# Attention with twelve split key tiles, row sums added by DMA, and output and query projections moved between steps

## The chip, the cores and the metric

The kernel runs on one core of a Trainium2 chip. The core has five engines, each with an in-order queue of its own: TensorE (PE in the rows; PEld is its weight load), VectorE (DVE), ScalarE (ACT), GpSimd (POOL) and SyncE (SP, which issues DMA). They meet at semaphores. DMA transfers run on 16 DMA engines. The metric is the device time of one launch in microseconds, as the median of several executions.

## The reference

Two pre-norm layers work on 2048 tokens of width 256. Layer 0 is a time-mixing recurrence and a feed-forward with low-rank experts; layer 1 is softmax attention with 16 heads and a feed-forward with eight routed experts. The change is in the attention of layer 1 alone, which is here without its weight format:

```python
q = x @ wq + bq;  k = x @ wk + bk;  v = x @ wv + bv          # 2048 tokens, 16 heads of 128
scores = jnp.einsum('bqhd,bkhd->bhqk', q, k) / jnp.sqrt(jnp.float32(HEAD_DIM))
attn = jax.nn.softmax(scores, axis=-1)
out = jnp.einsum('bhqk,bkhd->bqhd', attn, v).reshape(B, S, NUM_HEADS * HEAD_DIM)
return out @ wo + bo                                         # added to x
```

All is float32. The kernel makes a float32 product either as one plain product of float32 operands, or as a split product: each operand is a high part in a rounded format (fp32r) and the rest as a low part, and three passes (high by high, high by low, low by high) are added up in PSUM (function `three`, lines 881 to 883).

## The kernel before

The attention (function `attention`, line 1482) takes 64 blocks u, each one head by 512 queries (u // 4 is the head). A block has four chunks c of four key tiles of 128 keys. The program is a loop over steps s = 4u + c, the same loop on every engine, and each engine issues its part of a step in the order of the code. Scores stand with keys on partitions and queries along the row, so the row sums and maxima of the softmax run across partitions.

In step s TensorE makes the scores of chunk s (`score`, four split tiles into the four banks of `psum_s`). ScalarE copies them out in two halves into `prob` (`keep`, line 1847). VectorE takes the running maximum of the four banks (`largest`, lines 1937 and 1940), and only then may the next score product write a bank. At the first step of the next block TensorE turns the maxima (`turn_top`, line 1752), VectorE reduces them (`row_max`, line 1948), and TensorE spreads them over the partitions (`spread_top`, line 1760). Five steps behind its scores, a chunk is shifted by its maximum on VectorE (`shift`, line 1929, two halves), goes through exp on ScalarE (line 1853, two halves), and two of its four tiles are split: the high part by ScalarE (`split_hi`, line 1861, between the first exp and the second keep), the low part by GpSimd (`split_lo`, line 2079). Six steps behind, TensorE weighs the values (`weigh`): two plain products (line 1772), then two split ones.

GpSimd also adds all probabilities of a block into `acc2` (`add_up`, lines 2103, 2108, 2112) and folds them into `acc` (line 2117). VectorE turns `acc` in squares of 32 and reduces it (`sum_groups`, lines 1954 and 1958); SP sends the partial sums through DRAM (`move_sums`, lines 1673 and 1678), and VectorE inverts them (`invert_sums`). The output product of a block is made in two halves of 256 queries (`project_out`), and VectorE adds each to `x_tok` with the inverse sum as scale (`add`, line 1983).

The projections of q (one product per block, for the next block), of k (in the last block of each head, for the next head) and of v (eight jobs in blocks 0, 1 and 2 of every eight, for the next two heads) share two PSUM banks (`psum_w`) with the turned maxima and the output halves. The `jobs` table numbers them in order; a job may write its bank when the job two before it has been read (`claim`, against `w_free`).

Before the change, VectorE's order in a step is: shift, (low part of the output, step 2), shift, two maxima, (row maxima, step 0), two maxima, and then the step's other work: the second output addition in step 0, q's low half in step 1, the sums in step 2, inversion and first output addition in step 3, and what k and v jobs need. For the last block, where GpSimd does other work, VectorE adds the probabilities itself (`last_sums`, line 2012), all behind the last chunk.

## Time and profile before

| | |
|---|---|
| median of 3 runs | 2695.83 us (2695.45 to 2697.96) |
| the profiled execution | 2695.6 us, its span 2693.8 us |
| TensorE busy | 2562.2 us, 95% of the span |
| VectorE busy | 2153.8 us, 80% |
| ScalarE busy | 1669.6 us, 62% |
| GpSimd busy | 2180.4 us, 81% |
| granted TensorE clock, mean | 0.988 |
| attention, first score product to the end of its block of code | 490.9 to 2470.3 us |

The span is cut into stages by the program: time mixing and the first feed-forward up to 490 us, attention up to 2470 us, routed experts behind. A group of the page is one line, engine and operation; "idle before" is the time that the engine stood still ahead of such instructions, with what released it. TensorE's busy time counts overlapping passes once. A plain float32 product appears as two records, and the starts of the following records tell more of its cost than its own duration.

### The profile page before, as it was taken

The page shows a single profiled execution, that of the slowest core. Times are in us where ns is not written, and L with a number is a line of the kernel's source. Part 1 is how long each engine was busy: PE and PEld are TensorE (multiplying, and loading weights), DVE is VectorE, ACT ScalarE, POOL GpSimd, SP SyncE. Part 2 cuts the span into 40 slices and gives each one's busy share as a digit, 9 for nine tenths or more (in the row PEclk, how much of TensorE's full clock was granted, in tenths as well). Part 3 has the DMA queues.
Part 4 walks back from the last instruction along what each step waited for, and adds up shares of the span by engine and source line. Part 5 has one row for each costly group of instructions (what it writes and reads, how often), then busy time and mean ns, then how long its engine had stood idle before and what let it go on. Part 6 is the DMA issues. An engine that isn't in the chain of part 4 may idle for free. (4 is left out here: it accounts for less than half of the span.)

```text
span 2693.8 us, 32626 instructions
## 1 busy us (share of the span) xinstructions
PE 2562.2 (95%) x10837; PEld 1849.5 (69%) x10837; DVE 2153.8 (80%) x3080; ACT 1669.6 (62%) x1914; POOL 2180.4 (81%) x1109
## 2 busy tenths in 40 slices
PE   7986999799999999999999999999999999996998
PEld 2333776677777777777777777776777777764877
DVE  5767676588888888888888888888888888887365
ACT  2234232477767777776777677767767777775165
POOL 2543899299989998998899899889989998997466
PEclk9998999999999999999999999999999999998999
DMA  2002565100000000000000000000000000003721
GB/s 72 0 0 67 162 175 172 34 13 5 9 19 3 13 5 17 5 10 5 17 13 1 21 5 9 5 17 5 9 21 1 13 5 9 1 5 68 250 71 56
DMA packets 122488, 93.73 MB, mean 35 GB/s; under 512 B 55423, under 2 KB 110962, under 8 KB 122067
## 3 DMA queue, kind: packets, MB, share of 16 engines
q1 hardware_dynamic: 119346, 84.43, 11.1%
q0 software_dynamic: 2976, 7.22, 0.8%
q8 instruction: 89, 1.46, 0.2%
q14 instruction: 77, 0.62, 0.1%
HBM read 64.95 MB, written 27.56 MB: 34 GB/s over the span
## 5 line engine op out<-in xcount | busy, mean ns | idle before, releaser
L1940 DVE TENSOR_TENSOR at_top<-at_psum_s,at_top 128x512 f32<-128x512 f32 x960 | 662.0, 690 | 190.1 <-ACT at_prob L1847 166.9
L1847 ACT ACTIVATE at_prob<-at_psum_s 128x1024 f32<-128x1024 f32 x512 | 521.4, 1018 | 347.4 <-PE at_psum_s L883 347.4
L2079 POOL TENSOR_TENSOR at_p_lo<-at_prob,at_p_hi 128x1024 fp32r<-128x1024 f32 x256 | 616.3, 2408 | 4.7 <-PE at_psum_o L883 3.5
L1853 ACT ACTIVATE at_prob<-at_prob 128x1024 f32<-128x1024 f32 x512 | 538.5, 1052 | 109.0 <-DVE at_prob L1929 107.7
L1929 DVE TENSOR_TENSOR at_prob<-at_prob,at_psum_m 128x1024 f32<-128x1024 f32 x512 | 604.0, 1211 | 0.0
L2108 POOL TENSOR_TENSOR at_acc<-at_acc,at_prob 128x1024 f32<-128x1024 f32 x189 | 453.3, 2398 | 82.7 <-ACT at_prob L1853 71.1
L1772 PE MATMUL at_psum_o<-at_prob,at_v 128*128 128x512 f32 x1024 | 483.1, 594 | 7.6 <-issue 3.7
L2112 POOL TENSOR_TENSOR at_acc<-at_acc,at_prob 128x1024 f32<-128x1024 f32 x189 | 454.8, 2406 | 0.0
L881 PE MATMUL at_psum_s<-at_q_hi,sw_gate_up_hi 128*128 128x512 f32 x1024 | 402.6, 393 | 5.4 <-DVE sw_gate_up_lo L1921 5.4
L882 PE MATMUL at_psum_s<-at_q_lo,sw_gate_up_hi 128*128 128x512 f32 x1024 | 401.5, 392 | 0.0
L883 PE MATMUL at_psum_s<-at_q_hi,sw_gate_up_lo 128*128 128x512 f32 x1024 | 400.3, 391 | 0.0
L881 PE MATMUL at_psum_o<-at_p_hi,at_v_hi 128*128 128x512 f32 x512 | 294.1, 574 | 2.3 <-POOL at_p_lo L2079 2.1
L1772 PEld LDWEIGHTS at_psum_o<-at_prob,at_v 128*128 128x128 f32 x1024 | 188.6, 189 | 151.6 <-issue 124.2
L1861 ACT ACTIVATE at_p_hi<-at_prob 128x1024 fp32r<-128x1024 f32 x256 | 271.3, 1060 | 8.3
L2103 POOL TENSOR_TENSOR at_acc<-at_prob 128x1024 f32<-128x1024 f32 x63 | 151.4, 2403 | 122.8 <-ACT at_prob L1853 122.6
L881 PEld LDWEIGHTS at_psum_s<-at_q_hi,sw_gate_up_hi 128*128 128x128 f32 x1024 | 193.1, 189 | 43.1 <-DVE sw_gate_up_lo L1921 6.4
L883 PEld LDWEIGHTS at_psum_s<-at_q_hi,sw_gate_up_lo 128*128 128x128 f32 x1024 | 192.9, 188 | 42.9
L882 PEld LDWEIGHTS at_psum_s<-at_q_lo,sw_gate_up_hi 128*128 128x128 f32 x1024 | 193.1, 189 | 35.7
L883 PE MATMUL at_psum_o<-at_p_hi,at_v_lo 128*128 128x512 f32 x512 | 202.2, 395 | 0.0
L882 PE MATMUL at_psum_o<-at_p_lo,at_v_hi 128*128 128x512 f32 x512 | 199.7, 390 | 0.0
L881 PEld LDWEIGHTS at_psum_o<-at_p_hi,at_v_hi 128*128 128x128 f32 x512 | 96.6, 189 | 87.5 <-issue 51.5
L882 PEld LDWEIGHTS at_psum_o<-at_p_lo,at_v_hi 128*128 128x128 f32 x512 | 96.9, 189 | 62.7 <-issue 51.5
(348 smaller groups left out, 4602.9 us busy)
## 6 DMA issues: line engine op xcount, KB each, us to landing
ef_gate_up<-in_ef_gate_up SPq DMA_DIRECT2D x8, 1024.0 KB, 13.3
at_wq_split<-lf_pieces SPq DMA_DIRECT2D x8, 512.0 KB, 2.9
at_wk_split<-lf_pieces SPq DMA_DIRECT2D x8, 512.0 KB, 3.4
at_wv_split<-lf_pieces SPq DMA_DIRECT2D x8, 512.0 KB, 3.0
at_wo_split<-lf_pieces SPq DMA_DIRECT2D x8, 512.0 KB, 3.7
at_sum_rows<-at_group_sums SPq DMA_DIRECT2D x256, 2.0 KB, 1.5
ef_down<-in_ef_down SPq DMA_DIRECT2D x8, 512.0 KB, 12.6
ef_rows_in<-ef_zeros SPq DMA_DIRECT2D x23, 128.5 KB, 6.8
```

The source lines that it names most:

```text
L881: nc.tensor.matmul(out, a_hi, b_hi, start=start, stop=False, **kw)
L882: nc.tensor.matmul(out, a_hi, b_lo, start=False, stop=False, **kw)
L883: return nc.tensor.matmul(out, a_lo, b_hi, start=False, stop=stop, **kw)
L1772: nc.tensor.matmul(psum_o[:], v[:, plain_at[kt], half], prob[u % 2][:, kt, :], start=(c == 0 and t == PAIRED[c]), stop=False)
L1847: nc.scalar.activation(pair(u, c, half), psum_s[:, 2 * half:2 * half + 2, :], ACT.Copy).then_inc(kept, 1)
L1853: nc.scalar.activation(part, part, ACT.Exp, scale=SCALE).then_inc(exp_done, 1)
L1861: nc.scalar.activation(p_hi[:, at:at + PAIRED[c], :], prob[u % 2][:, c * KPC:c * KPC + PAIRED[c], :], ACT.Copy).then_inc(p_hi_ready, 1)
L1929: nc.vector.tensor_tensor(part, part, psum_m[:].unsqueeze(1).to_broadcast([P, 2, BT]), ALU.subtract).then_inc(shifted, 1)
L1940: nc.vector.tensor_tensor(top[:, u % 2, :], psum_s[:, t, :], top[:, u % 2, :], ALU.max).then_inc(maxed, 1)
L2079: nc.gpsimd.tensor_tensor(p_lo[:, at, :], part, p_hi[:, at, :].bitcast(F32), ALU.subtract).then_inc(p_lo_ready, 1)
L2108: nc.gpsimd.tensor_tensor(acc2[:], acc2[:], pair(u, c, 0), ALU.add).then_inc(summed, 1)
L2112: nc.gpsimd.tensor_tensor(acc2[:], acc2[:], pair(u, c, 1), ALU.add).then_inc(summed, 1)
```

## The change

The attention's step loop gets a third split tile per chunk, other row sums, and another order:

- Three of four tiles of a chunk are split (`PAIRED` = 3, twelve of sixteen key tiles). Their parts lie in a ring of five (`PAIR_RING`), so a chunk's split runs as two tiles and one, or as three single ones where the ring wraps. The values are stored to match: the first job of two tiles is split whole, the second half split and half plain.
- `prob` is a ring of seven chunks in place of two whole blocks.
- The row sums are no longer added by GpSimd's arithmetic. SP copies the first chunk's two halves into `sums`, and GpSimd issues two accumulating DMAs for each later chunk. GpSimd folds `sums` to one tile in two additions, one block later.
- The sums' transpose and reduction on VectorE stand in step 3 between the shifts and the maxima; the transposed tile lies in the idle half of `top`.
- q is projected in step 2 ("the third step") in place of step 1. Both output halves are made in step 1 of the block three later, the first ahead of the value product, the second behind it; both additions and the inversion follow on VectorE in the same step.
- For the last block VectorE's additions are spread over the steps, and TensorE turns the sums (`turn_last_sums`) in place of the way through DRAM.

```diff
+    CHUNK_RING, PAIRED, PAIR_RING = 7, 3, 5
+    def pieces(n):
+        at = PAIRED * n % PAIR_RING
+        return ((0, 2), (2, 1)) if at + 2 <= PAIR_RING else ((0, 1), (1, 1), (2, 1))
...
+    def outputs(u, c):
+        if u == U + 1 and c < 2:
+            return (c,)
+        return (0, 1) if c == 1 and 3 <= u <= U else ()
...
-        if c == 1 and u + 1 < U:
+        if c == 2 and u + 1 < U:
             job(("q", *divmod(u + 1, NB)))
...
+            def wait_sums(eng, u, c, half):
+                if c == 0:
+                    eng.wait_ge(sums_begun[half], 16 * (u + 1))
+                else:
+                    eng.wait_ge(sums_added[half], 16 * (u * (CH - 1) + c))
...
+                    def begin_sums(u):
+                        for half in range(2):
+                            sp.wait_ge(exp_done, 2 * u * CH + half + 1)
+                            if u >= 1:
+                                sp.wait_ge(folded, 2 * u - 1 + half)
+                            sp.dma_start(sums_half(half), pair(u, 0, half)).then_inc(sums_begun[half], 16)
...
+                        for t in range(PAIRED):
+                            pe.wait_ge(p_lo_ready, PAIRED * n + t + 1)
...
+                    def turn_last_sums():
+                        key = ("sum", U - 1)
+                        claim(key)
+                        pe.wait_ge(folded, 2 * (U - 1) + 1)
+                        for t in range(TPB):
+                            last = nc.tensor.transpose(bank(key)[:, bass.ts(t, P)], acc[:, bass.ts(t, P)], ident[:])
...
+                        for half in outputs(u, c):
+                            if half == 0 or u == U + 1:
+                                project_out(u - 3, half)
                         if 0 <= pu < U:
                             weigh(pu, pc)
                         if c == 0 and 1 <= u <= U:
                             spread_top(u - 1)
...
+                        for half in outputs(u, c):
+                            if half == 1 and u <= U:
+                                project_out(u - 3, half)
...
-                        if u >= 2 and half == 0:
-                            act.wait_ge(pv_done, (u - 2) * CH + c + 1)
-                            act.wait_ge(summed, ((u - 2) * CH + c + 1) * 2)
+                        old = u * CH + c - CHUNK_RING
+                        if old >= 0:
+                            if half == 0:
+                                act.wait_ge(pairs_weighed, PAIRED * (old + 1))
+                            wait_sums(act, *divmod(old, CH), half)
...
+                        if c == 3 and 2 <= u < U + 1:
+                            sum_groups(u - 2)
                         if u < U:
                             largest(u, c, 0)
...
-                        if c == 2 and 2 <= u < U + 2:
-                            sum_groups(u - 2)
-                        if c == 3 and 2 <= u < U + 2:
-                            invert_sums(u - 2)
-                            add(u - 2, 0)
-                        if c == 0 and 3 <= u < U + 3:
+                        if c == 1 and 3 <= u < U + 2:
+                            invert_sums(u - 3)
+                            add(u - 3, 0)
                             add(u - 3, 1)
...
-                        if s == U * CH + SUB:
-                            last_sums()
+                        if s == U * CH + 3:
+                            last_sums(0)
+                        if 1 <= s - U * CH - 2 < CH:
+                            last_sums(s - U * CH - 2)
...
-                    def add_up(u, c):
...
-                            nc.gpsimd.tensor_tensor(acc2[:], acc2[:], pair(u, c, 0), ALU.add).then_inc(summed, 1)
...
+                    def add_half(u, c, half):
+                        pool.wait_ge(exp_done, 2 * (u * CH + c) + half + 1)
+                        wait_sums(pool, u, c - 1, half)
+                        pool.dma_start(sums_half(half), pair(u, c, half), accum_op=ALU.add
+                                       ).then_inc(sums_added[half], 16)
+
+                    def fold(u):
+                        for half in range(2):
+                            wait_sums(pool, u, CH - 1, half)
+                        nc.gpsimd.tensor_tensor(sums_half(1), sums_half(0), sums_half(1), ALU.add).then_inc(folded, 1)
...
+                        nc.gpsimd.tensor_tensor(acc[:], sums[:, 2, :], sums[:, 3, :], ALU.add).then_inc(folded, 1)
...
+                            for half in range(2):
+                                if ec >= 1 and eu < U - 1 and half == 1:
+                                    add_half(eu, ec, 0)
+                                for t, count in pieces(s - SUB):
+                                    if (t >= 2) == half:
+                                        split_lo(eu, ec, t, count)
+                        if ec == 0 and 1 <= eu < U:
+                            fold(eu - 1)
+                        if ec >= 1 and 0 <= eu < U - 1:
+                            add_half(eu, ec, 1)
```

## Rows read from the trace of the kernel before

**Rows 1.** The page, part 1: busy time, share and instructions of each engine.

```profile
PE 2562.2 (95%) x10837; PEld 1849.5 (69%) x10837; DVE 2153.8 (80%) x3080; ACT 1669.6 (62%) x1914; POOL 2180.4 (81%) x1109
```

**Rows 2.** Windows, eight blocks: length, busy (instructions) by engine, clock, DMA share, GB/s.

```profile
1338.90:1366.00 27.10, 27.10 (x117) 19.85 (x116) 24.29 (x34) 19.77 (x21) 24.75 (x12) 1.00 0.02 1
1366.00:1394.00 28.00, 27.24 (x116) 19.67 (x115) 24.96 (x35) 20.90 (x23) 27.27 (x13) 1.00 0.05 11
...
1484.70:1519.60 34.90, 34.37 (x176) 26.87 (x175) 28.56 (x42) 22.06 (x24) 27.82 (x13) 1.00 0.01 1
...
1548.10:1580.70 32.60, 32.60 (x140) 24.36 (x139) 28.49 (x41) 24.56 (x28) 30.06 (x14) 1.00 0.01 1
sum 241.80, PE 239.75 PEld 178.86 DVE 210.76 ACT 174.81 POOL 219.05; mean PE 29.97 PEld 22.36 DVE 26.35 ACT 21.85 POOL 27.38
```

**Rows 3.** Timeline, weighing of one chunk: start, length, engine, line, operation.

```profile
1406.65 1.88 PE L1772 MATMUL at_psum_o<-at_prob,at_v 128*128 128x512 f32 x4
...
1408.60 0.39 PE L882 MATMUL at_psum_o<-at_p_lo,at_v_hi 128*128 128x512 f32 x1
...
1409.75 0.39 PE L881 MATMUL at_psum_s<-at_q_hi,sw_gate_up_hi 128*128 128x512 f32 x1
```

**Rows 4.** Timeline of VectorE in a plain block (steps 1, 2, 3, 0).

```profile
1375.41 2.34 DVE L1929 TENSOR_TENSOR at_prob<-at_prob,at_psum_m 128x1024 f32<-128x1024 f32 x2
...
1381.64 0.75 DVE L1921 SCALAR_TENSOR_TENSOR at_q_lo<-at_psum_w,at_cols,at_q_hi 128x512 fp32r<-128x512 f32 x1
1382.31 1.21 DVE L1929 TENSOR_TENSOR at_prob<-at_prob,at_psum_m 128x1024 f32<-128x1024 f32 x1
...
1388.68 0.70 DVE L1954 STREAM_TRANSPOSE at_acc_turned<-at_acc 128x512 f32<-128x512 f32 x1
...
1390.02 2.34 DVE L1929 TENSOR_TENSOR at_prob<-at_prob,at_psum_m 128x1024 f32<-128x1024 f32 x2
...
1394.36 1.42 DVE L1940 TENSOR_TENSOR at_top<-at_psum_s,at_top 128x512 f32<-128x512 f32 x2 [0.68 <-ACT at_prob L1847]
...
1396.97 2.34 DVE L1929 TENSOR_TENSOR at_prob<-at_prob,at_psum_m 128x1024 f32<-128x1024 f32 x2
...
1402.69 0.88 DVE L1983 SCALAR_TENSOR_TENSOR x_tok<-at_psum_w,at_rsum,x_tok 128x256 f32<-128x256 f32 x2
1403.48 1.21 DVE L1929 TENSOR_TENSOR at_prob<-at_prob,at_psum_m 128x1024 f32<-128x1024 f32 x1
```

**Rows 5.** Timeline of TensorE, the spread of the row maxima in that block.

```profile
1373.21 0.65 PE L1760 MATMUL at_psum_m<-ident,at_row_top 128*128 128x128 f32 x4 [0.76 <-DVE at_row_top L1948]
```

**Rows 6.** Groups by line: count, busy us, mean ns, idle before and releaser.

```profile
L2079 POOL TENSOR_TENSOR at_p_lo<-at_prob,at_p_hi 128x1024 fp32r<-128x1024 f32 x256 | 616.3, 2408 | 4.7 <-PE at_psum_o L883 3.5 <-ACT at_p_hi L1861 1.1
...
L2117 POOL TENSOR_TENSOR at_acc<-at_acc 128x512 f32<-128x512 f32 x63 | 81.1, 1287 | 4.9
...
L1868 ACT ACTIVATE at_oT_hi<-at_psum_o 128x512 fp32r<-128x512 f32 x64 | 38.3, 598 | 29.9 <-PE at_psum_o L883 29.9
```

**Rows 7.** DMA queues (packets, MB, share) and issues (count, KB, us to landing).

```profile
q0 software_dynamic: 2976, 7.22, 0.8%
...
at_wq_split<-lf_pieces SPq DMA_DIRECT2D x8, 512.0 KB, 2.9
...
at_wo_split<-lf_pieces SPq DMA_DIRECT2D x8, 512.0 KB, 3.7
...
ef_before<-ef_tokens,ef_row_ids POOLq DMA_INDIRECT x23, 2.9
...
ef_rows_in<-ef_x_norm,ef_slot POOLq DMA_INDIRECT x16, 5.1
```

**Rows 8.** Line 2704, GpSimd's scatters: shortest, median and longest ns.

```profile
L2704 POOL DMA_INDIRECT out_dram<-ef_result,ef_row_ids x23: 999/2912/2919, 2576.0 to 2687.5; - x23
```

**Rows 9.** Timeline of TensorE at the end of attention.

```profile
2462.42 0.55 PE L881 MATMUL at_psum_w<-at_wo_hi,at_oT_hi 128*128 128x256 f32 x1 [10.06 <-issue]
```

**Rows 10.** Line 2012, VectorE's last additions: shortest, median and longest ns.

```profile
L2012 DVE TENSOR_TENSOR at_top<-at_top,at_prob x6: 1224/1852/3180, 2448.5 to 2458.6; 128x1024 f32<-128x1024 f32 x6
```

More of the change, by code:

```diff
@@ L1537, in attention @@
             job(("k", u // NB + 1, c))
-        if c == 3 and 2 <= u < U + 2:
-            job(("out", u - 2, 0))
-        if c == 0 and 3 <= u < U + 3:
-            job(("out", u - 3, 1))
+        for half in outputs(u, c):
+            job(("out", u - 3, half))
+        if (u, c) == (U + 1, 2):
+            job(("sum", U - 1))
+        if s >= LAST_OUT:
+            job(("out", U - 1, s - LAST_OUT))
         g, pairs = values(s)
@@ L1594, in attention @@
             v_hi, v_lo = (sb(f"at_v_{part}", [P, len(split_at), 2 * HD], F32R) for part in ("hi", "lo"))
[L1595 to L1597 removed]
+            p_hi, p_lo = (sb(f"at_p_{part}", [P, PAIR_RING, BT], F32R) for part in ("hi", "lo"))
+            prob = sb("at_prob", [P, CHUNK_RING, KPC, BT])
             top = sb("at_top", [P, 2, BT])
             row_top = sb("at_row_top", [P, KPC])
[L1600 removed]
+            ones = top[:, 0, 0:P]
+            sums = sb("at_sums", [P, KPC, BT])
             acc = sb("at_acc", [P, BT])
+            bo = acc[:, 0:D]
+            group_sums = sb("at_group_sums", [P, KPC * TPB])
+            token_sums = sb("at_token_sums", [P, KPC * TPB])
             oT_hi, oT_lo = sb("at_oT_hi", [P, BT], F32R), sb("at_oT_lo", [P, BT], F32R)
             rsum = sb("at_rsum", [P, 2, TPB])
[L1604 to L1606 removed]
             psum_s = ps("at_psum_s", [P, KPC, BT])
@@ L1630, in attention @@
             paired_jobs = [n for n in range(KT // 2) if 2 * n in split_at]
-            halves = {key: n for n, key in enumerate(k for k in jobs if k[0] in "qk")}
-            first_rows = prob[1][:, 0:2, :].rearrange("p a n -> p (a n)").rearrange("p (j d) -> p j d", j=TPB)
+            halves = {key: n for n, key in enumerate(k for k in jobs if k[0] in "qk" or k[0] == "v" and k[2] in paired_jobs)}
+            first_rows = prob[:, 4, 0:2, :].rearrange("p a n -> p (a n)").rearrange("p (j d) -> p j d", j=TPB)
             first_psum = [psum_o[:], psum_m[:]]
@@ L1794, in _ @@
                     pe.wait_ge(bo_steps, 1)
-                    nc.tensor.matmul(psum_o[:, 0:D], ones[:], v_bias[:], start=True, stop=True).then_inc(bo_steps, 1)
+                    nc.tensor.matmul(psum_o[:, 0:D], ones, v_bias[:], start=True, stop=True).then_inc(bo_steps, 1)
                     project(0, 0, 0)
@@ L1821, in _ @@
                             spread_top(u - 1)
-                        if c == 3 and 2 <= u < U + 2 and u != U:
-                            project_out(u - 2, 0)
-                        if c == 0 and 3 <= u < U + 3 and u != U + 1:
-                            project_out(u - 3, 1)
+                        for half in outputs(u, c):
+                            if half == 1 and u <= U:
+                                project_out(u - 3, half)
+                        if (u, c) == (U + 1, 2):
+                            turn_last_sums()
+                        if s >= LAST_OUT:
+                            project_out(U - 1, s - LAST_OUT)
                         g, pairs = values(s)
@@ L1966, in invert_sums, with invert_last_sums @@
                         dve.wait_ge(row_sums, 4 * u + 3)
+                        nc.vector.reciprocal(rsum[:, u % 2, :], rsum[:, u % 2, :]).then_inc(row_sums, 1)
+                    def invert_last_sums():
+                        key, u = ("sum", U - 1), U - 1
+                        dve.wait_ge(w_ready, jobs[key] + 1)
+                        nc.vector.tensor_reduce(rsum[:, u % 2, :], bank(key).rearrange("p (t k) -> p t k", t=TPB), AX.X,
+                                                ALU.add).then_inc(w_free, 1)
+                        dve.wait_ge(w_free, jobs[key] + 1)
                         nc.vector.reciprocal(rsum[:, u % 2, :], rsum[:, u % 2, :]).then_inc(row_sums, 1)
@@ L1990, in take_v @@
                         paired, plain, psum = v_tiles(key)
+                        if paired:
+                            dve.wait_ge(hi_ready, halves[key] + 1)
                         if plain:
@@ L2119, in _ @@
-                    nc.gpsimd.memset(ones[:], 1.0).then_inc(bo_steps, 1)
+                    def add_half(u, c, half):
[4 more added lines that the diff above has]
+                    def fold(u):
+                        for half in range(2):
+                            wait_sums(pool, u, CH - 1, half)
+                        nc.gpsimd.tensor_tensor(sums_half(1), sums_half(0), sums_half(1), ALU.add).then_inc(folded, 1)
+                        pool.wait_ge(folded, 2 * u + 1)
+                        if u >= 1:
+                            pool.wait_ge(row_sums, 4 * (u - 1) + 1)
+                        nc.gpsimd.tensor_tensor(acc[:], sums[:, 2, :], sums[:, 3, :], ALU.add).then_inc(folded, 1)
```

214 lines of the change are left out of this document (96 added, 118 removed).

## The prediction

> **What bounds the kernel now.** I read the page's busy shares first: TensorE is busy for 95% of the span, VectorE and GpSimd for 80% and 81%, ScalarE for 62% [rows 1]. No engine but TensorE is near the end by its sum, but shares are averages, so I cut the attention stage into its 64 blocks (one head by 512 queries) at the first score product of each. Eight blocks in a row repeat to a tenth of a microsecond: together 241.8 us, of which TensorE 239.75, all at a granted clock of 1.00 [rows 2]. Two kinds matter. In a block that carries projections of the next head (32.60 us, 34.90 us) TensorE is the bound. A plain block takes 27.10 us when it follows a heavy one and 28.00 us when it follows a plain one; there TensorE works 27.24 and stands still for 0.76 ahead of the spread of the row maxima, waiting for VectorE [rows 2, 5].
>
> What VectorE does in a plain block is a loop with ScalarE: the first shift, then on ScalarE exp, high split and the second keep, then the last two maxima. VectorE's steps there last 6.90, 7.71, 6.95 and 6.51 us, which is the whole 28.07 [rows 4]. The bare loop, from the shift at 1396.97 to the end of the last maximum at 1402.69, is about 5.7 us; the rest of each step is what VectorE does behind it. GpSimd is full too: eleven passes of 2.41 and one of 1.29 make 27.8 us a block [rows 6].
>
> **The change part by part.**
>
> *The third split tile.* A chunk of four key tiles is weighed by two plain products and two split ones. From the first plain product at 1406.65 to the next score product at 1409.75 are 3.10 us, and the last five split passes go at (1409.75 - 1408.60)/5 = 0.23 each [rows 3]. A split tile is three passes, 0.69; a plain one is (3.10 - 6 x 0.23)/2 = 0.86. One plain tile becomes split: -0.17 us a chunk, -0.68 a block, and on TensorE this is the path itself. Over 256 chunks that is -43.5 us.
>
> ScalarE pays one more split of 512 columns a chunk, 0.60 like its other 512-column copies [rows 6], behind the second exp, off the loop. It is covered: ScalarE works 20.90 of a plain block's 28.00 us [rows 2], and with four more splits 23.3 of some 27; it runs while VectorE has its last maxima and next shift to do. I allow 0.1 us, in steps with nothing behind the maxima. Without that cover it would be 256 x 0.6 = 154 us. For a chunk in five the first two tiles are split singly, which is 0.14 more. The odd v jobs are now half split, half plain, so ScalarE and VectorE take them in turn: about 0.4 us for four jobs in eight blocks.
>
> *Work moved on VectorE.* The sums' transpose and reduction, 1.34 us [rows 4], go from behind the maxima of step 2 to between the shifts and the maxima of step 3, where VectorE idles 0.68 before the last two maxima [rows 4]. Both additions and the inversion meet in step 1 (2 x 0.79 + 0.40), q's low half goes to step 2 (0.67 from its start at 1381.64 to the next shift). The loop of a plain block becomes 5.7 (step 0), 5.7 + 1.98, 6.37 + 0.67, 5.76 + 1.34 - 0.68, and the 0.1 above: 27.0 us, against TensorE's 27.1 - 0.7 = 26.4. So the two of eight blocks that VectorE bounds lose about 1.0 each (28.0 to 27.0) and the other six 0.68.
>
> Something comes back in the blocks with v jobs: at step 1 the first of two v products needs the bank of the first output half, which VectorE frees only behind its maxima, inversion and one addition. I take 0.6 us per eight blocks for it (0 to 1.5). Per eight blocks: -6 x 0.68 - 2 x 1.0 + 0.6 = -5.5, and for 64 blocks -43 us. Putting one output half ahead of the value product has no other cost: its 0.7 us is moved, not added. The weight loads on SP's queue wait one to two steps longer for their jobs and are still needed two steps later; SP also waits for the two folds now, with the sums' stores and those loads queued behind, two steps ahead of their use. I cost all this at nothing; a late load would cost its own 2 to 4 us once per head.
>
> *Sums by DMA.* GpSimd loses seven passes of 2.41 a block. It keeps split-low (2.41 + 1.29 a chunk: 14.8), folds with 2.41 + 1.29, and issues six accumulating transfers of 512 KB a block; SP issues two plain copies. No row shows an accumulating transfer. Its issue on GpSimd is bounded by indirect ones: the scatters into the output take 1.0 us at the shortest and 2.91 at the median [rows 8]. I take 1.0, because the long ones stand beside a VectorE operation with both inputs in SBUF, and the attention's steady operations read one input from PSUM. GpSimd then has 18.5 + 6 x 1.0 = 24.5 us a block, under 27.0; it becomes the bound of plain blocks from 1.4 us an issue on.
>
> The Trainium skill ("SBUF — State Buffer", Who interferes with whom) says that a VectorE instruction with two SBUF inputs contends with GpSimd's reads; the spread of the additions in the last sums, 1.2 to 3.2 us beside GpSimd, agrees [rows 10]. By that rule the cheap issue is the right end.
>
> Landing, X: an indirect transfer of 128 KB lands 2.9 us after its issue (gather), 5.1 in the burst of scatters. Software-queue packets moved 7.22 MB in 0.8% of 16 engines' span, 20.9 KB a microsecond per engine: 0.4 us for 128 KB and 1.6 for 512 KB, or 3.1 if the destination is read as well [rows 7]. So X is at least 2.9 - 0.4 + 1.6 = 4.1 and at most 5.1 - 0.4 + 3.1 = 7.8; I take 2.9 - 0.4 + 3.1 = 5.6, nearest to the unhurried gather.
>
> The Trainium skill ("Collectives: The Full Stack", The bandwidth ceiling) gives two source reads, not the addition, as what halves an adding transfer. No run here shows it; by that rule 5.6 rather than 4.1 holds, which brings the first rival nearer.
>
> Each block has a chain: first fold 2.4, the copy that begins the next sums 3.3 (512 KB copies land in 2.9 to 3.7 [rows 7]), three additions in order, then the fold again: 5.7 + 3X. With 5.6 it is 22.5 us and hides under any block; GpSimd, which waits in order and has split-low queued behind, then never waits long. Up to X = 7.1 it stays under 27.0.
>
> *The end.* Behind the last value product TensorE waits 10.06 us, for VectorE adds up the last block's sums in seven additions in a row [rows 9]; the sums' DMA trip follows. Now the additions are spread over three steps and the turn is made by TensorE. The additions are as many and still lie beside GpSimd, so I take 4 us (0 to 9).
>
> **Sum:** -43 - 4 = -47 us on the profiled execution's 2695.6 (span 2693.8, and 1.8 around it; the median of the runs is 2695.83): **2649 us**. Bounds: the blocks give -29 if the v blocks return 1.5 and the two plain ones save only 0.5, and -58 if nothing returns and those two fall to TensorE's 26.4; the end 0 to -9. That is -29 to -67, 2629 to 2667.
>
> **The rivals.**
>
> *The additions' chain becomes the clock (slower).* Place: GpSimd waits for the previous addition of the same half, with split-low behind it in order, and TensorE's value product behind that; ScalarE's keep waits for the sums of the chunk seven back. Price: 5.7 + 3X a block. Against the present mean of 30.2 it decides from X = 8.2 on. At X = 9 a block is 32.7, 2.5 more than now: 64 x 2.5 = 160, 2855 us. For it: nothing shows how fast an engine adds, and 7.8 is near. Against it: the transfer engines are nearly idle in this stage (a share of 0.01 to 0.05 in the blocks shown [rows 2]). The same end comes if an issue costs 2.91: GpSimd has 36 us a block, some 370 us more. 18% together.
>
> *The gain is half taken back (a wait replaces the wait).* X of 7.1 to 8.0, or issues of 1.4 to 2.0, stretch the plain blocks by 1 to 2 us and leave the heavy ones; or VectorE's loop, full at 27.0, slips in the v blocks. Three of eight blocks at +1.3 give 8 x 3.9 = 31 back: 2680 us. 16%.
>
> *Nothing is gained:* both together, 2690 to 2701. 6%.
>
> **How the numbers follow.** 58% for 2629 to 2667, 16% for 2667 to 2690, 6% for 2690 to 2701, 18% for above, 2% for below. The likeliest is 2649. The range 2629 to 2700 holds 80%. A measurement tells 0.2%, 5.4 us, from no change: faster 0.76, same 0.06, slower 0.18.
>
> **What would show it.** Right: the eight blocks make 236 to 237 us in place of 241.8; a chunk's weighing takes 2.93; the two plain blocks fall to about 27.0; GpSimd's accumulating issues last about 1 us, and the fold never waits more than a microsecond for a transfer. Wrong: GpSimd's fold or additions idle behind DMA, ScalarE's keep released by DMA, or TensorE's split products released by split-low in most chunks. A gain without the weighing at 2.93 would also be wrong.

## The result, and the profile after

The changed kernel takes 2699.73 us (median of 20 runs, 2698.07 to 2705.04), the kernel before 2695.68 (20 runs): a ratio of 1.0019, with an interval of 1.0013 to 1.0025. So it is 4 us slower where 47 us less were forecast. The profiled execution took 2705.04 us, its span is 2703.3; it is 5.3 us above the median. Against the profiled execution of the kernel before it starts attention 3.4 us later, in stages that the change leaves alone.

The page's busy shares, answering to [rows 1]:

```profile
PE 2548.2 (94%) x11097; PEld 1895.7 (70%) x11097; DVE 2146.6 (79%) x3110; ACT 1851.9 (69%) x2253; POOL 1944.7 (72%) x1416
```

GpSimd has lost 236 us of work, as intended; ScalarE has gained 182. TensorE has lost only 14, not 43, and its share fell. Part of its waiting counts as busy: the record of a pass lasts 0.39 us, while passes in a row start 0.23 apart, so that a wait shows some 0.16 shorter than it is. In e8 below, where it hardly waits, TensorE's busy time is 2519.8, 42 less than before. The same eight blocks as in [rows 2], windows with the same columns (length, then busy time of PE, PEld, DVE, ACT and POOL, granted clock, DMA share, GB/s):

```profile
1340.00:1367.30 27.30, 26.49 (x119) 20.41 (x117) 24.52 (x36) 23.07 (x28) 22.32 (x18) 1.00 0.70 152
1367.30:1395.00 27.70, 26.85 (x119) 20.30 (x119) 24.95 (x36) 23.76 (x28) 23.61 (x18) 1.00 0.72 152
...
1422.60:1455.90 33.30, 32.54 (x143) 24.94 (x144) 28.18 (x40) 26.47 (x31) 24.29 (x17) 1.00 0.70 147
1455.90:1485.20 29.30, 29.30 (x144) 23.46 (x143) 26.34 (x38) 24.88 (x30) 23.54 (x18) 1.00 0.72 153
1485.20:1520.40 35.20, 33.78 (x180) 27.75 (x179) 28.54 (x44) 25.95 (x33) 23.62 (x18) 1.00 0.57 121
...
sum 242.50, PE 236.30 PEld 183.92 DVE 210.69 ACT 197.61 POOL 188.55; mean PE 29.54 PEld 22.99 DVE 26.34 ACT 24.70 POOL 23.57
```

Eight blocks take 242.5 us where 236 to 237 were forecast. TensorE now stands still for 6.2 of them (242.50 - 236.30); before it was 2.05 [rows 2]. The plain block after a heavy one takes 27.30 instead of 27.10, the second plain one 27.70 instead of 28.00, a block with k jobs 33.30 instead of 32.60, the one with most v jobs 35.20 instead of 34.90. Only the block at 1455.90, where TensorE never waits, has about the forecast 0.68 less (29.26 between first score products, 29.92 before).

The weighing itself did what was forecast. Timeline of TensorE, one chunk, answering to [rows 3]:

```profile
1385.38 1.02 PE L1809 MATMUL at_psum_o<-at_prob,at_v 128*128 128x512 f32 x2
...
1388.10 0.40 PE L883 MATMUL at_psum_o<-at_p_hi,at_v_lo 128*128 128x512 f32 x1
1388.33 0.39 PE L881 MATMUL at_psum_s<-at_q_hi,sw_gate_up_hi 128*128 128x512 f32 x1
```

From 1385.38 to the next score product are 2.95 us (forecast 2.93, before 3.10). The waits say where it went (engine, line and what it waited for; us in total, times, longest; 600 to 2350 us of the span):

```profile
POOL at_p_lo L2144 <- DMA at_sums<-at_prob: 87.1, 42, 3.3
DVE at_top L1990 <- ACT at_prob L1895: 67.3, 92, 1.3
DVE at_q_lo L1969 <- ACT at_q_hi L1884: 54.9, 58, 1.5
PE at_psum_s L881 <- DVE at_top L1990: 23.4, 29, 0.9
DVE sw_gate_up_lo L1969 <- ACT sw_gate_up_hi L1884: 21.9, 29, 0.8
PEld at_psum_w L881 <- DVE sw_gate_up_lo L1969: 17.0, 14, 1.5
PEld at_psum_w L881 <- DVE x_tok L2041: 11.2, 7, 1.6
```

TensorE waits in three places, each time for VectorE: 29 times at the first score of a block for the maxima, 14 times in the k blocks for the bank that k's low half frees, 7 times in the v blocks for the bank that the first output half's addition frees. And VectorE waits for ScalarE: 58 times for q's high copy, 0.95 us on the mean. The timelines of ScalarE and of VectorE around one such wait:

```profile
1387.56 1.05 ACT L1901 ACTIVATE at_prob<-at_prob 128x1024 f32<-128x1024 f32 x1
1388.65 0.63 ACT L1908 ACTIVATE at_p_hi<-at_prob 128x512 fp32r<-128x512 f32 x1
1389.18 0.67 ACT L1884 ACTIVATE at_q_hi<-at_psum_w,at_cols 128x512 fp32r<-128x512 f32 x1
...
1387.70 1.42 DVE L1990 TENSOR_TENSOR at_top<-at_psum_s,at_top 128x512 f32<-128x512 f32 x2 [0.17 <-ACT at_prob L1895]
1389.89 0.75 DVE L1969 SCALAR_TENSOR_TENSOR at_q_lo<-at_psum_w,at_cols,at_q_hi 128x512 fp32r<-128x512 f32 x1 [0.77 <-ACT at_q_hi L1884]
1390.55 2.34 DVE L1977 TENSOR_TENSOR at_prob<-at_prob,at_psum_m 128x1024 f32<-128x1024 f32 x2
```

Behind the second exp ScalarE first makes the third tile's high split (1388.65), then q's high copy. VectorE has only its last two maxima to do meanwhile (1387.70 to 1389.12) and stands still until 1389.89, with the next shift queued behind. GpSimd's first row puts 42 idle stretches, up to 3.3 us long, down to the accumulating transfers; e4 prices them.

### The profile page after: what moved, and what is told of

The parts are those of the page before. It is cut to its first block and busy times, and to the rows that moved or that the text cites. A ratio compares the mean times of both kernels' runs of the same rounds, so it can differ in the third digit from the quotient of the medians.

```text
span 2703.3 us, 34964 instructions
## 1 busy us (share of the span) xinstructions
PE 2548.2 (94%) x11097; PEld 1895.7 (70%) x11097; DVE 2146.6 (79%) x3110; ACT 1851.9 (69%) x2253; POOL 1944.7 (72%) x1416
## 5 line engine op out<-in xcount | busy, mean ns | idle before, releaser
L2144 POOL TENSOR_TENSOR at_p_lo<-at_prob,at_p_hi 128x512 fp32r<-128x512 f32 (+1 forms) x563 | 1012.3, 1803 | 423.0 <-issue 225.1
L1908 ACT ACTIVATE at_p_hi<-at_prob 128x512 fp32r<-128x512 f32 (+1 forms) x563 | 438.3, 787 | 43.0 <-PE at_psum_o L883 16.5
L881 PE MATMUL at_psum_s<-at_q_hi,sw_gate_up_hi 128*128 128x512 f32 x1024 | 411.8, 402 | 32.1 <-DVE at_top L1990 27.2
L881 PE MATMUL at_psum_o<-at_p_hi,at_v_hi 128*128 128x512 f32 x768 | 407.8, 531 | 8.3 <-POOL at_p_lo L2144 8.3
L2166 POOL DMA_DIRECT2D at_sums<-at_prob x378 | 373.4, 988 | 14.2 <-DMA at_sums<-at_prob 8.7
L883 PE MATMUL at_psum_o<-at_p_hi,at_v_lo 128*128 128x512 f32 x768 | 304.9, 397 | 0.0
L882 PE MATMUL at_psum_o<-at_p_lo,at_v_hi 128*128 128x512 f32 x768 | 302.8, 394 | 0.0
L1809 PE MATMUL at_psum_o<-at_prob,at_v 128*128 128x512 f32 x512 | 263.8, 597 | 5.8 <-DVE at_oT_lo L2029 4.7
L882 PEld LDWEIGHTS at_psum_o<-at_p_lo,at_v_hi 128*128 128x128 f32 x768 | 146.1, 190 | 84.3 <-issue 61.8
L883 PEld LDWEIGHTS at_psum_o<-at_p_hi,at_v_lo 128*128 128x128 f32 x768 | 145.4, 189 | 33.7
L2172 POOL TENSOR_TENSOR at_sums<-at_sums 128x1024 f32<-128x1024 f32 x63 | 151.5, 2405 | 16.9 <-DMA at_sums<-at_prob 16.8
```

The source lines that it names most:

```text
L881: nc.tensor.matmul(out, a_hi, b_hi, start=start, stop=False, **kw)
L882: nc.tensor.matmul(out, a_hi, b_lo, start=False, stop=False, **kw)
L883: return nc.tensor.matmul(out, a_lo, b_hi, start=False, stop=stop, **kw)
L1809: nc.tensor.matmul(psum_o[:], v[:, plain_at[kt], half], prob[:, n % CHUNK_RING, t, :], start=(c == 0 and t == PAIRED), stop=False)
L1908: nc.scalar.activation(p_hi[:, pair_slots(n, t, count), :], prob[:, n % CHUNK_RING, t:t + count, :], ACT.Copy).then_inc(p_hi_ready, count)
L2144: nc.gpsimd.tensor_tensor(p_lo[:, at, :], prob[:, n % CHUNK_RING, t:t + count, :], p_hi[:, at, :].bitcast(F32), ALU.subtract).then_inc(p_l ...
```

## The experiments

Theory A: the third split is not covered, because q's, k's and v's high copies stand behind it on ScalarE and VectorE's loop stands behind those. Rivals: B, VectorE's own new order; C, the accumulating transfers; D, the end. Ratios are to the kernel before, with 95% intervals; each was taken against runs of the kernel before beside it (medians 2694.6 to 2696.0). The last column is the length of the same eight blocks.

| kernel | median us | ratio | eight blocks |
|---|---|---|---|
| before | 2695.68 | 1 | 241.8 |
| changed | 2699.73 | 1.0019 (1.0013 to 1.0025) | 242.5 |
| e1, q and k ahead of the third split | 2667.22 | 0.9895 (0.9880 to 0.9909) | 238.5 |
| e2, sums behind the maxima | 2751.25 | 1.0216 (1.0202 to 1.0229) | 249.1 |
| e3, two split tiles | 2682.10 | 0.9954 (0.9940 to 0.9968) | 241.1 |
| e4, no accumulating transfers | 2692.73 | 0.9991 (0.9983 to 1.0000) | 242.5 |
| e5, e1 + second keep first | 2640.68 | 0.9803 (0.9790 to 0.9816) | 235.1 |
| e6, e1 + other end | 2664.54 | 0.9888 (0.9873 to 0.9903) | 238.4 |
| e7, e1 + v jobs moved | 2659.14 | 0.9869 (0.9851 to 0.9888) | 236.9 |
| e8, e5 + e6 + e7 | 2632.19 | 0.9772 (0.9758 to 0.9785) | 234.0 |
| e9, changed + second keep first | 2667.68 | 0.9902 (0.9887 to 0.9917) | 238.5 |
| e10, e8 with two split tiles | 2665.12 | 0.9887 (0.9872 to 0.9902) | 239.1 |
| e11, before + second keep first | 2684.70 | 0.9961 (0.9947 to 0.9975) | 241.2 |

**e1** turns one order on ScalarE.

```diff
                             exp(eu, ec, half)
                             for t, count in pieces(s - SUB):
-                                if (t >= 2) == half:
+                                if half == 0 and t < 2:
                                     split_hi(eu, ec, t, count)
...
                             project_hi(1, u // NB + 1, c)
+                        if 0 <= eu < U:
+                            split_hi(eu, ec, 2, 1)
```

> The changed kernel with one order turned on ScalarE: the high copies of q and k stand ahead of the third tile's high split instead of behind it. Theory A (the third split was not covered: VectorE waits for q's and k's high copy behind it, 0.95 us 58 times and 0.75 us 29 times, and then frees banks and maxima late): VectorE's waits for at_q_hi and sw_gate_up_hi nearly vanish, plain blocks fall from 27.65 towards 27.0 and the blocks with k jobs from 33.27 towards 32.5; 20 to 30 us less than the changed kernel, 2670 to 2680. Theory B (VectorE's new order costs it: the sums' transpose and reduction stand ahead of the maxima of step 3, both additions ahead of the next shift in step 1): the waits for q's copy go, but the waits of TensorE's step-0 score for the maxima stay; under 10 us less, 2690 or more.

Measured: 2667.22 us, 32.5 less than the changed kernel, a little more than theory A's 20 to 30. The windows of the second plain block and of a block with k jobs, and the sum:

```profile
1350.60:1377.60 27.00, 26.84 (x118) 20.22 (x119) 24.89 (x36) 23.58 (x28) 23.51 (x18) 1.00 0.71 152
...
1404.60:1437.20 32.60, 32.52 (x143) 24.91 (x144) 29.04 (x41) 26.17 (x32) 24.45 (x17) 1.00 0.73 153
...
sum 238.50, PE 236.17 PEld 183.89 DVE 210.81 ACT 195.63 POOL 188.60; mean PE 29.52 PEld 22.99 DVE 26.35 ACT 24.45 POOL 23.57
```

27.00 and 32.60 as theory A said; 4.0 us per eight blocks, 32 in all, is the whole difference. The wait for q's copy is 0.1 us a block, as in the kernel before. Theory B is out as the main cause, for VectorE's order is unchanged in e1. Timeline of ScalarE in e1: q's copy now ends at 1372.48, as VectorE ends its maxima (1372.41), and the third split lies behind it, where nobody waits for it yet.

```profile
1371.80 0.68 ACT L1884 ACTIVATE at_q_hi<-at_psum_w,at_cols 128x512 fp32r<-128x512 f32 x1
1372.37 0.63 ACT L1908 ACTIVATE at_p_hi<-at_prob 128x512 fp32r<-128x512 f32 x1
```

**e2** moves the sums' transpose and reduction.

```diff
-                        if c == 3 and 2 <= u < U + 1:
-                            sum_groups(u - 2)
                         if u < U:
                             largest(u, c, 0)
...
                             largest(u, c, 1)
+                        if c == 3 and 2 <= u < U + 1:
+                            sum_groups(u - 2)
```

> The changed kernel with the sums' transpose and reduction (1.34 us) behind the maxima of step 3 instead of ahead of them. Theory B: TensorE's wait for the maxima at the first score of a plain block, about 1.0 us 29 times, goes; about 25 us less, 2675. Theory A: VectorE's loop is as long as before, only the next step's shift is 1.34 later in place of the maxima; within 8 us of the changed kernel's 2700, and TensorE's stall moves to the spread of the maxima or to the score of step 1.

Measured: 2751.25, 51.5 us more than the changed kernel; neither theory had that. The three plain blocks and the one with the last v jobs make 111.4 us (26.7, 28.4, 28.3, 28.0), in the changed kernel 111.5: there the wait only changed its place, as theory A said. The loss is in the blocks with k jobs, 36.2 us instead of 33.2 or 33.3. Timelines of VectorE in the step ahead of such a block and of TensorE at the second output half in it, and then windows (length, PE busy, granted clock, DMA share, GB/s):

```profile
1440.63 1.42 DVE L1990 TENSOR_TENSOR at_top<-at_psum_s,at_top 128x512 f32<-128x512 f32 x2 [0.77 <-ACT at_prob L1895]
...
1457.94 0.39 PE L881 MATMUL at_psum_w<-at_wo_hi,at_oT_hi 128*128 128x256 f32 x1 [1.86 <-DVE sw_gate_up_lo L1969]
```

```profile
1457.00:1459.00 2.00, 1.06 (x8) 1.00 0.11 21
1459.00:1461.00 2.00, 2.00 (x6) 0.53 0.00 0
1461.00:1463.00 2.00, 2.00 (x7) 0.62 0.00 0
1463.00:1465.00 2.00, 2.00 (x11) 1.00 0.97 389
```

VectorE idles 0.77 us ahead of its last two maxima, time that the sums had filled, makes the sums behind them and enters the k block later. TensorE's wait for the bank has grown from 0.8 to 1.9 us on the mean (10.9 and 26.5 us in 14 waits). Behind the wait shown the clock is granted at 0.53 and 0.62, close to the lower of its two levels (1.2 instead of 2.4 GHz): the next twelve score passes take 4.34 us instead of 2.73. The same slow passes stand behind each of these 14 waits. So of the 51 us some 16 are the longer wait and some 23 the clock; the rest is not traced here.

**e3** goes back to two split tiles: `PAIRED, PAIR_RING = 2, 4`, and `pieces` gives `((0, 2),)`.

> The changed kernel with two split tiles a chunk (ring of four) instead of three; all else as changed. If TensorE's work were what counts everywhere, weighing goes back to 3.10 us a chunk: 43 us more, 2743. Theory A: with the third split goes the work that stands ahead of q's and k's copies on ScalarE, so that some 25 us of waits go with it: 2715 to 2725. If VectorE's order alone sets the time (theory B in its strong form), nothing is lost: 2700 to 2705.

Measured: 2682.10, below all three forecasts. With q behind the third split, the third tile costs 17.6 us (2682.10 to 2699.73); with q ahead of it, it gains 14.9 (2682.10 to 2667.22), a third of the forecast 43; e5 and e10 show what held the rest. And the rest of the change, without the third tile, is 12 us better than the kernel before (0.9954): its plain blocks take 27.10, TensorE's own work.

**e4** leaves the additions out.

```diff
-                    eng.wait_ge(sums_added[half], 16 * (u * (CH - 1) + c))
+                    eng.wait_ge(sums_begun[half], 16 * (u + 1))
...
                                 if ec >= 1 and eu < U - 1 and half == 1:
-                                    add_half(eu, ec, 0)
...
-                            add_half(eu, ec, 1)
...
-                        nc.gpsimd.tensor_tensor(acc[:], sums[:, 2, :], sums[:, 3, :], ALU.add).then_inc(folded, 1)
+                        nc.gpsimd.tensor_scalar(acc[:], sums[:, 2, :], 1.0, None, ALU.add).then_inc(folded, 1)
```

> The changed kernel without the six accumulating transfers of a block: the row sums hold the first chunk alone, plus 1.0 so that they can be inverted, so the output is not the reference's. Theory C (the transfers or GpSimd's issues and waits for them hold the loop): 15 us or more less, 2685 or lower. Theories A and B: the transfers are hidden; 0 to 8 us less, all of it at the end, where the fold of block 62 no longer waits 3.94 us.

Measured: 2692.73, 7.0 us less, and none of it in the blocks:

```profile
sum 242.50, PE 236.20 PEld 183.95 DVE 210.81 ACT 197.73 POOL 150.61; mean PE 29.53 PEld 22.99 DVE 26.35 ACT 24.72 POOL 18.83
```

The same 242.50 with 38 us less on GpSimd and a DMA share near 0.13 instead of 0.70. From the first score of the last block to the end of the span it is 301.2 us instead of 310.5. Theory C is out for the blocks; the transfers cost something at the end alone, 9.3 us in this pair of executions.

**e5** puts the second keep ahead of the first high split, on top of e1.

```diff
-                        for half in range(2):
-                            if u < U:
-                                keep(u, c, half)
...
+                        if u < U:
+                            keep(u, c, 0)
+                        if 0 <= eu < U:
+                            exp(eu, ec, 0)
+                        if u < U:
+                            keep(u, c, 1)
+                        if 0 <= eu < U:
+                            for t, count in pieces(s - SUB):
+                                if t < 2:
+                                    split_hi(eu, ec, t, count)
+                            exp(eu, ec, 1)
```

> e1 with one more order turned on ScalarE: the second copy of the scores (keep) stands ahead of the high split of the first two tiles. Theory A (what is left between e1 and the forecast is VectorE's loop through ScalarE: shift, exp, split, second keep, maxima): the split's 1.06 us leaves the loop, VectorE's waits for ScalarE's keep nearly vanish, plain blocks fall from 26.98 to TensorE's 26.4, the banks in the k and v blocks come free earlier (32.6 to 32.0, 35.2 to 34.4); 20 to 29 us less than e1, 2638 to 2647. Rival: the high split comes 1 us later, GpSimd's low split and TensorE's split products with it; then TensorE waits for at_p_lo in most chunks and nothing is gained, 2665 to 2690.

Measured: 2640.68. The second plain block and the sum:

```profile
1337.80:1364.20 26.40, 26.40 (x119) 20.62 (x118) 24.93 (x35) 22.91 (x28) 23.46 (x18) 1.00 0.75 158
...
sum 235.10, PE 234.32 PEld 185.31 DVE 211.00 ACT 191.28 POOL 188.49; mean PE 29.29 PEld 23.16 DVE 26.38 ACT 23.91 POOL 23.56
```

Plain blocks stand at TensorE's 26.40, TensorE's idle time is down to 0.8 us, and TensorE's busy time is 234.3, the forecast 239.75 - 8 x 0.68. The rival's price, a later split, does not show. The blocks with k jobs fall from 32.6 to 32.1, the heaviest with v jobs from 35.3 to 34.6.

**e6** turns the end.

```diff
-                        if ec == 0 and 1 <= eu < U:
+                        if 1 <= eu < U and ec == (eu == U - 1):
                             fold(eu - 1)
...
-                        if c == 3 and 2 <= u < U + 1:
-                            sum_groups(u - 2)
+                        if c == 3 and 2 <= u < U or (u, c) == (U + 1, 0):
+                            sum_groups(min(u, U) - 2)
...
-                        if s == U * CH + 3:
+                        if s == U * CH + 4:
                             last_sums(0)
+                            last_sums(1)
-                        if 1 <= s - U * CH - 2 < CH:
+                        if 2 <= s - U * CH - 2 < CH:
                             last_sums(s - U * CH - 2)
```

> e1 with the order of the end turned: GpSimd folds block 62's sums behind the low splits of the last block's second chunk instead of its first, and VectorE's transpose and reduction of these sums and the first two additions of the last block stand behind the last chunk's shifts. Theory D (the end lost some 11 us against the forecast because the last shift stands behind a fold that waits for accumulating transfers): the last value product comes 7 us earlier; 4 to 8 us less than e1, 2659 to 2663. Rival: the last block's seven additions only move behind the last value product, as they stood in the kernel before, and TensorE waits for them: within 2 us of e1.

Measured: 2664.54, 2.7 us less than e1, with intervals that overlap; between the two forecasts. TensorE's turn of the last sums in e6, and where the next stage's first operation starts on GpSimd, in e1 and in e6:

```profile
2433.08 1.09 PE L1824 MATMUL at_psum_w<-ident,at_acc 128*128 128x128 f32 x4 [8.37 <-DVE at_acc L2079]
```

```profile
2444.40 0.31 POOL L2354 MEMSET ef_zeros<- 128x256 f32 x1 [3.32 <-POOLq L1686]
```

```profile
2439.84 0.31 POOL L2355 MEMSET ef_zeros<- 128x256 f32 x1 [3.86 <-POOLq L1686]
```

The rival was right about the sums: they only moved behind the last value product, and the turn starts where it did (2433.53 in e1). The next stage still starts 4.6 us earlier in this execution. In e1 GpSimd ends its split of the shared expert's weights at 2441.1, behind VectorE's last addition at 2439.5; in e6 it ends at 2436.0, ahead of it. So in these two executions it was GpSimd's late end, not the sums, that held the next stage. Part of that is the transfers' own. Without them, in e4, the next stage starts 0.31 us behind GpSimd's last operation, in e1 3.32:

```profile
2468.11 0.31 POOL L2348 MEMSET ef_zeros<- 128x256 f32 x1 [0.31 <-POOLq L1686]
```

Line 1686 opens the block of attention's code. What fills the 3.0 us is not shown; in e4, without GpSimd's transfers, they are gone.

**e7** moves the v jobs.

```diff
-    V_JOBS = ((0,), (1,), (2,), (3, 4), (5,), (6,), (7,))
+    V_JOBS = ((0,), (1, 2), (3, 4), (), (5,), (6,), (7,))
```

> e1 with the v jobs of the next heads placed so that none stands in a step with the two output halves: (0) (1,2) (3,4) () (5) (6) (7) instead of (0) (1) (2) (3,4) (5) (6) (7). If the wait of the first v product for the bank of the first output half (1.55 us, 7 times) is a loss of its own, these blocks fall from 35.2 to about 33.9: 7 x 1.3 = 9 us less, 2658. If VectorE's step there is too long anyway, the wait moves to the next score product: within 3 us of e1.

Measured: 2659.14, 8.1 us less than e1, with intervals that just touch; the blocks decide. Of the two blocks that carry most of these jobs, one rises from 29.2 to 30.7 us and the other falls from 35.3 to 32.2: 1.6 per eight blocks, so the bank wait was a loss of its own.

**e8** is e1 with all three.

> e1 with all three edits of e5, e6 and e7. If their gains are independent: 2667 - 25 - 6 - 9 = 2627. If e5 alone cures the bank waits that e7 moves: 2635 to 2640.

Measured: 2632.19, the fastest version, 62 us below the kernel before; it lies between its two forecasts, 5 short of the independent sum.

```profile
sum 234.00, PE 234.00 PEld 185.13 DVE 211.03 ACT 191.43 POOL 188.63; mean PE 29.25 PEld 23.14 DVE 26.38 ACT 23.93 POOL 23.58
```

In these eight blocks no wait of TensorE shows.

**e9** is e5's order without e1's: in e5's lines the third tile's `split_hi(eu, ec, 2, 1)` stands right behind `exp(eu, ec, 1)`.

> The changed kernel with e5's order alone: the second keep ahead of the high split of the first two tiles, and the third tile's high split still ahead of the high copies of q, k and v. Theory A as it stands now (the third split's place costs only because VectorE's loop is full; with 1 us of slack a step the wait of 0.95 for q's copy falls into it): within 6 us of e5, 2641 to 2647. Rival (the place itself costs, slack or not): most of the 32 us that e1 gained are missing, 2660 to 2672.

Measured: 2667.68, 27 us above e5: the forecast from theory A missed, and the time is the rival's. Windows of the second plain block and of one with k jobs, and the waits:

```profile
1348.00:1374.80 26.80, 26.80 (x119) 20.22 (x119) 24.87 (x36) 23.07 (x28) 23.44 (x18) 1.00 0.72 153
...
1401.60:1434.90 33.30, 32.55 (x144) 24.95 (x144) 28.09 (x40) 26.05 (x31) 24.41 (x18) 1.00 0.74 152
```

```profile
DVE at_q_lo L1973 <- ACT at_q_hi L1884: 62.4, 59, 1.7
DVE sw_gate_up_lo L1973 <- ACT sw_gate_up_hi L1884: 36.4, 28, 1.8
PEld at_psum_w L881 <- DVE sw_gate_up_lo L1973: 16.6, 14, 1.2
```

In the plain blocks the slack does take up the wait, all but 0.1 to 0.4 us of it (26.4 in e5). In the k blocks it does not: 33.3 against 32.1, and two such blocks in eight make 2.4 of the 3.4 us. For these the rival was right. There k's low half frees the bank that the second output half needs in the same step, so TensorE stands directly behind the copy; no slack in the loop reaches that. So theory A had to be mended by these rows: the third split's place costs at two places of different kind, a full loop in the plain blocks and a bank chain in the k blocks. No run changes one of the two alone.

**e10** is e8 with e3's edit, **e11** the kernel before with e5's (its one `split_hi(eu, ec)` behind `keep(u, c, 1)`).

> e8 with two split tiles a chunk instead of three, with the same orders. In e8 TensorE is nowhere late in the blocks shown, so the third tile's 0.17 us a chunk should all count: 2632 + 43 = 2675. If a part of it is still hidden behind other waits: 2650 to 2668.

> The kernel before, with the second keep ahead of the high split, and nothing else. Theory A: VectorE's loop sets two plain blocks in eight there too and makes the score wait in the blocks with v jobs; 2 x 1.0 + 0.7 + 0.7 = 3.4 us less per eight blocks, 27 us in all, 2668. Rival: GpSimd, with 27.8 us of work a block, becomes the bound of the plain blocks at once: 2680 to 2690.

e10: 2665.12, 33 us above e8: not the forecast 43, but inside the second forecast. The eight blocks give 239.1 against 234.0, 5.1 of the forecast 5.4; but from the first block to the last it is 35.9 us, for not all blocks gain alike, and the end is 2.5 us shorter without the third tile. With the waits gone, the third tile is worth three quarters of its price. e11: 2684.70, 11 us less than the kernel before instead of 27: the rival's time. A plain block of e11, with GpSimd busy for 27.36 of 27.90 us:

```profile
1387.90:1415.80 27.90, 27.33 (x117) 19.81 (x115) 24.99 (x36) 20.30 (x22) 27.36 (x13) 1.00 0.08 20
```

TensorE's one wait in it, 0.57 us, is for GpSimd's low split. In the kernel before, GpSimd was the next bound right behind VectorE's loop. With the sums by DMA and two split tiles the plain blocks of e3 and e10 take 27.1; those kernels have another order on VectorE as well, so that the part of the sums alone is not separated.

## Why the prediction was wrong, step by step

**The step that failed** is the one on ScalarE: "It is covered", with 0.1 us allowed in steps with nothing behind the maxima. The sum compared ScalarE's busy time with the block's length, 23.3 in 27, and looked at the steps without q, k or v. In the steps with them the copy of q or k stands behind the split in ScalarE's order. In the block shown above, 2.29 us pass from the start of the second exp to the end of q's copy (1387.56 to 1389.85); VectorE begins its last maxima 0.14 later and has 1.42 to do. The 0.73 left over is nearly the whole of the 0.77 that it waits. In place of the 0.1 allowed, a step with q costs a wait of 0.95 on the mean, and e1 gives the order its price: 32 of the 41.6 us by which the blocks missed.

**"No other cost"** for the output half ahead of the value product was wrong in the k blocks: the other half stands two jobs behind k in the same step and waits for k's bank, 1.2 us 14 times in the changed kernel (the weight load's wait), and most of what e9 loses against e5. The failed step feeds this wait too: with k's copy ahead of the split (e1) 0.5 of the 1.2 are left. In the v blocks the allowance (0.6 per eight blocks, 0 to 1.5) was too small: the wait was 1.6, and e7 got 8 us for it.

**VectorE's loop at 27.0** in plain blocks came out, 27.00 in e1, where the split is out of its way, and 27.70 in the changed kernel; but its terms did not, so the sum is right in part by luck. From shift to shift the steps 0 to 3 of e1 take 5.73, 8.21, 6.64 and 6.44 us, where the sum had 5.7, 7.68, 7.04 and 6.42. Step 1 is 0.5 longer, for VectorE waits there for the second keep:

```profile
1363.15 1.42 DVE L1992 TENSOR_TENSOR at_top<-at_psum_s,at_top 128x512 f32<-128x512 f32 x2 [1.14 <-ACT at_prob L1895]
```

Step 2 is 0.4 shorter. And the loop bound more blocks than the two that were charged for it. In e1 eight blocks still take 238.5 against the forecast 236.3, most of it in the k blocks: 32.6, where a TensorE that bounds them alone would have 31.9. e5, which takes the first split out of the loop, brings them to 32.1 and the plain ones to TensorE's 26.40. The sums' place ahead of the maxima was sound: behind them (e2) the plain blocks gain nothing and the k blocks lose 2.9 us.

**The weighing** was right: 2.95 a chunk, and TensorE's work in eight blocks is 234.0 in e8 (239.75 - 8 x 0.68 = 234.3).

**Sums by DMA** were right in their prices and hidden in the blocks, but not free of waits. Groups of the page, and its rows on issue to landing, answering to [rows 7, 8]:

```profile
L2166 POOL DMA_DIRECT2D at_sums<-at_prob x378 | 373.4, 988 | 14.2 <-DMA at_sums<-at_prob 8.7
...
L2172 POOL TENSOR_TENSOR at_sums<-at_sums 128x1024 f32<-128x1024 f32 x63 | 151.5, 2405 | 16.9 <-DMA at_sums<-at_prob 16.8
...
at_sums<-at_prob POOLq DMA_DIRECT2D x378, 512.0 KB, 5.3
at_sums<-at_prob SPq DMA_DIRECT2D x126, 512.0 KB, 2.9
```

An issue takes 0.99 us (1.0 taken), a landing 5.3 (5.6 taken). That GpSimd "never waits long" was wrong: 42 times a low split of its starts late behind a transfer, by up to 3.3 us, and the fold waits up to 1.5, where the forecast allowed 1. e4, without the additions, has the same eight blocks, so these waits cost nothing there. The Trainium skill ("Collectives: The Full Stack", The bandwidth ceiling) says of ReduceScatter that it is the add's two source reads that make it slower than a copy, and not the adding. The 5.3 beside the 2.9 of the plain copy of the same size would fit that; but the two go through different queues, and no run here separates the causes.

**The end** was forecast at -4 and is +7.5 us (310.5 from the last block's first score to the end of the span, 303.0 before). Timelines of GpSimd, VectorE and TensorE there:

```profile
2443.87 2.34 POOL L2172 TENSOR_TENSOR at_sums<-at_sums 128x1024 f32<-128x1024 f32 x1 [3.94 <-DMA at_sums<-at_prob]
...
2447.51 10.24 POOL L2144 TENSOR_TENSOR at_p_lo<-at_prob,at_p_hi 128x512 fp32r<-128x512 f32 x5
...
2447.58 0.71 DVE L2004 STREAM_TRANSPOSE at_top<-at_acc 128x512 f32<-128x512 f32 x1 [5.75 <-POOL at_acc L2176]
...
2451.22 5.38 DVE L2072 TENSOR_TENSOR at_top<-at_top,at_prob 128x1024 f32<-128x1024 f32 x2
2456.52 2.34 DVE L1977 TENSOR_TENSOR at_prob<-at_prob,at_psum_m 128x1024 f32<-128x1024 f32 x2
...
2448.83 0.80 PE L881 MATMUL at_psum_o<-at_p_hi,at_v_hi 128*128 128x512 f32 x1 [6.25 <-POOL at_p_lo L2144]
```

The step that failed here is the one that asked what spreads the additions, but not what the fold of block 62 has queued behind it. GpSimd waits 3.94 us in it for a transfer, with the low splits behind (TensorE 6.25 late), and VectorE waits 5.75 with the last shift behind. Then five splits of 512 take 2.05 us each beside VectorE's additions of 2.69, where 512 columns took GpSimd 1.29 [rows 6]. The Trainium skill ("SBUF — State Buffer", Who interferes with whom) says that a VectorE instruction with two SBUF inputs contends with GpSimd's reads; these rows agree.

Without the additions by DMA (e4) the end is 301.2, so 9.3 of the 11.5 us that it missed go with the transfers in this pair of executions, 7.9 of them before the next stage starts: the wait in the fold with what it holds up, and 3.0 us behind GpSimd's last operation (see e6). Even so the end gains only 1.8 on the kernel before, not 4.

**Together:** the blocks missed by 41.6 us (forecast -43, measured -1.4 from the first score to the last block), the end by 11.5; with the 3.4 ahead of attention that is 56.5, against 56.0 (2705.04 - 2649) of the profiled execution. Of the rivals, the second had the right kind, waits that replace waits around VectorE's loop, but named v blocks, transfers and issues, not ScalarE's queue, and its 31 us were too few. The measured 2699.73 lies in the range of the third, 2690 to 2701; that is chance, for its reason, slow transfers or issues besides the slipping loop, did not come: e4 has the same blocks without them.

## What to carry to other kernels

An operation put on an engine with idle time is covered only if nothing that the loop needs stands behind it in that engine's order: compare, step by step, what lies ahead of each awaited copy with what its reader still has to do, not busy shares. Put work that nobody waits for last (a split used one step later behind a copy used at once); in this kernel that order alone decides whether the third tile gains 15 us or costs 18. And a job that is moved next to others must be checked for the bank of the job two places ahead, whose release may hang on the very engine that the change loads.

## What the hardware showed beyond that

In e2, waits of TensorE of 1.8 to 2.2 us in 14 blocks with k jobs were each followed by slow passes; behind the one shown, of 1.86 us, the granted clock was 0.53 and 0.62 in the next two stretches of 2 us, which cost 1.6 us more. Waits of 1.0 to 1.4 in the changed kernel were not followed by a fall (the clock stays at 1.00 in its k and v blocks). The length of the wait alone does not decide: at the start of attention e2 has one of 1.90 us (at 592) and the changed kernel one of 2.04 (at 508), and the clock stays at 1.00 behind both. And transfers with a DMA share of 0.57 to 0.76 in the blocks cost the compute engines nothing there that could be measured: e4, without the additions and with a share near 0.13, has the same 242.50.
